# TensorE's stage order and PSUM banks in a windowed-attention and convolution kernel: keys ahead of the projection, y turned in the second slot

**Profile.** One profiled execution on the slowest core, in us unless ns is written; L12 is line 12 of the kernel. 1 busy time (PEld: TensorE's weight loads), 2 busy tenths in 40 slices (PEclk: granted clock), 3 DMA queues, 4 the chain that ended last, 5 costly groups with the idle time before them and its releaser, 6 DMA issues.

```text
span 1741.7 us, 52800 instructions
## 1 busy us (share of the span) xinstructions
PE 1428.9 (82%) x21430; PEld 905.7 (52%) x21430; DVE 1197.4 (69%) x2103; ACT 1098.6 (63%) x1920; POOL 890.9 (51%) x842
## 2 busy tenths in 40 slices
PE   5588888887988888878797888888798888888786
PEld 2255555554665555555465555555456555555455
DVE  4377788766667788767556877876665776776644
ACT  0277777766467777767446777776645777777534
POOL 0266666654106666666113766665510667667400
PEclk8599999988899999999799999998889999999998
DMA  9013322211562222211354223221146211110265
GB/s 219 5 30 83 84 71 69 57 39 39 113 188 76 65 65 69 69 40 40 88 120 152 67 78 84 73 61 39 31 106 177 75 38 37 38 37 22 50 129 170
DMA packets 95213, 134.49 MB, mean 77 GB/s; under 512 B 18808, under 2 KB 68184, under 8 KB 94168
## 3 DMA queue, kind: packets, MB, share of 16 engines
q1 hardware_dynamic: 87656, 126.85, 28.3%
q10 hardware_dynamic: 7408, 5.61, 1.5%
HBM read 78.02 MB, written 27.70 MB: 61 GB/s over the span
## 4 chain that ended last, share of the span: by engine, by line
PE 35%; ACT 17%; POOL 16%; issue 16%; DVE 8%; SPq 4%; DMA 3%; POOLq 0%; ACTq 0%; DVEq 0%
PE ps_qk L1085 8%; POOL area L389 7%; POOL area L394 5%; ACT v L508 5%; ACT area L524 4%; PE ps_t L1229 4%; POOL xn L405 3%; PE ps_s L1053 3%; PE ps_qk L1036 3%; PE ps_o L1079 3%; PE ps_qk L1032 3%; PE ps_vy L1042 2%; ACT kk L498 2%; ACT q L490 2%; PE ps_qk L1229 2%
## 5 line engine op out<-in xcount | busy, mean ns | idle before, releaser
L389 POOL TENSOR_TENSOR area<-area,mx 128x768 f32<-128x768 f32 x256 | 376.8, 1472 | 299.3 <-DVE mx L793 299.3
L394 POOL TENSOR_TENSOR area<-area,rc 128x768 f32<-128x768 f32 x256 | 376.7, 1471 | 126.0 <-DVE rc L801 119.6
L513 ACT ACTIVATE area<-area 128x768 f32<-128x768 f32 x256 | 215.2, 841 | 134.2 <-POOL area L389 134.0
L788 DVE TENSOR_TENSOR area<-ps_s,bias 128x768 f32<-128x768 f32 x256 | 238.7, 932 | 61.0 <-PE ps_s L1053 58.6
L498 ACT ACTIVATE kk<-ps_qk,qkb,qkm 96x512 f32<-96x512 f32 x256 | 184.2, 768 | 143.2 <-PE ps_qk L1036 143.2
L806 DVE SCALAR_TENSOR_TENSOR area<-xn,gst,ps_qk 96x512 f32<-96x512 f32 x125 | 92.9, 743 | 251.5 <-PE ps_qk L1085 251.5
L1053 PE MATMUL ps_s<-kk,q 32*64 32x128 f32 x6144 | 178.5, 285 | 105.3 <-ACT kk L498 102.9
L797 DVE TENSOR_REDUCE sm<-area 128x12 f32<-128x768 f32 x256 | 241.9, 945 | 11.2 <-ACT area L513 10.4
L793 DVE TENSOR_REDUCE mx<-area 128x12 f32<-128x768 f32 x256 | 242.8, 948 | 4.6
L1053 PEld LDWEIGHTS ps_s<-kk,q 32*64 32x64 f32 x6144 | 115.9, 134 | 237.2 <-issue 122.2
L1066 PE MATMUL ps_t<-idn,area 128*128 128x128 f32 x1536 | 223.6, 283 | 10.1 <-issue 6.7
(11 more groups left out here) (147 smaller groups left out, 1847.3 us busy)
## 6 DMA issues: line engine op xcount, KB each, us to landing
x<-x SPq DMA_DIRECT2D x64, 408.0 KB, 4.9
out<-x SPq DMA_DIRECT2D x60, 384.0 KB, 4.9
slab<-in_x SPq DMA_DIRECT2D x32, 576.0 KB, 7.1
chunk<-in_x SPq DMA_DIRECT2D x96, 192.0 KB, 2.4
area<-toep SPq DMA_DIRECT2D x96, 128.0 KB, 3.3
slab<-toep SPq DMA_DIRECT2D x80, 128.0 KB, 3.2
slab<-in_x SPq DMA_DIRECT2D x32, 192.0 KB, 6.3
x<-in_x SPq DMA_DIRECT2D x4, 768.0 KB, 18.9
```

The lines of the kernel that those rows point to most:

```text
L389: nc.gpsimd.tensor_tensor(s[i % 4], s[i % 4], mx[i % 4][:].unsqueeze(2).broadcast_to([P, GH, N]), ALU.subtract).then_inc(s_sub, 1)
L394: nc.gpsimd.tensor_tensor(s[i % 4], s[i % 4], rc[i % 4][:].unsqueeze(2).broadcast_to([P, GH, N]), ALU.mult).then_inc(s_p, 1)
L513: nc.scalar.activation(s[i % 4], s[i % 4], ACT.Exp).then_inc(s_exp, 1)
L788: tt(s[i % 4].rearrange("p (e j a) k -> p e j (a k)", e=2, a=2), ps_s[:, :, 0:2 * P].rearrange("p j (e n) -> p e j n", e=2), term, ALU.add ...
```

**Timings so far.**

| what | value |
|---|---|
| median of 3 runs | 1744.95 us (1743.49 to 1744.96) |
| the profiled execution's own time | 1743.63 us |
| its span in the profile | 1741.7 us |
| TensorE matmuls busy | 1428.9 us (82%) |
| VectorE busy | 1197.4 us (69%) |
| ScalarE busy | 1098.6 us (63%) |
| GpSimd busy | 890.9 us (51%) |
| mean granted TensorE clock | 0.95 of full speed |

**Computes.**

```python
xs = roll(x, (-4, -4)); xw = windows_of_8x8(xs)          # (windows, 64, 96)
q, k, v = split(xw @ qkv_w.T + qkv_b)                    # 6 heads of 16
attn = softmax((q * SCALE) @ k.T + bias + MASK)          # 64 x 64 per window and head
out = roll(unwindow((attn @ v) @ proj_w.T + proj_b), (4, 4))
...
x = x + L0_conv_ref(_gn(x), ...)                         # the attention above
x = x + L1_conv_ref(_gn(x), ...)                         # taps from pooled means, then depthwise 7 x 7
```

**Change tried.** TensorE's order within a unit becomes: first slot turning of the probabilities, scores, keys, projection, attention; second slot turning of the probabilities, turning of y, scores, values, queries, attention. The values go to ps_qk, where the keys are; the queries go to ps_vy, where the projection and the turned y are. ScalarE, VectorE and GpSimd follow: the square of y, the copy of y into x1 move to the second slot, y is finished behind the maxima, values are copied out ahead of queries, and GpSimd subtracts the maxima first in both slots. The stretch between two samples is put in a matching order (not shown in full).

```diff
@@ GpSimd, row
-                        if h == 1 and left >= AHEAD:
+                        if left >= AHEAD:
                             sub_max(i + AHEAD, n + AHEAD)
...
                             mult(i + AHEAD - 1, n + AHEAD - 1)
-                        if h == 0 and left >= AHEAD:
-                            sub_max(i + AHEAD, n + AHEAD)
@@ ScalarE, row
                         evac_pt(n)
+                        if h == 1 and not start:
+                            square(b, r if k > 0 else r - 1, (k - 1) % KU)
                         if not (last and i + AHEAD - 1 >= 2 * KU):
                             exp(i + AHEAD - 1, n + AHEAD - 1)
                         if h == 0:
-                            if not start:
-                                square(b, r if k > 0 else r - 1, (k - 1) % KU)
                             if not (last and k >= 2):
                                 evac_k(ua + 2, k % 2)
                         else:
...
+                            if not (last and k == KU - 1):
+                                evac_v(ua + 1, (k + 1) % 2)
                             if not (last and k >= 1):
                                 evac_q(ua + 3, (k + 1) % 2)
-                            if not (last and k == KU - 1):
-                                evac_v(ua + 1, (k + 1) % 2)
@@ VectorE, row
-                        if h == 0:
-                            if not start:
...
-                                finish_y(b, r if k > 0 else r - 1, (k - 1) % KU)
-                            if left >= AHEAD - 1:
-                                row_sum(i + AHEAD - 1, n + AHEAD - 1)
-                                invert(i + AHEAD - 1, n + AHEAD - 1)
-                        if left >= AHEAD:
-                            add_bias(ahead, n + AHEAD, edge, int(bottom))
...
-                        if h == 0 and not start:
+                        if h == 1 and not start:
...
                             evac_y(b, r if k > 0 else r - 1, (k - 1) % KU)
                         if left >= AHEAD:
+                            add_bias(ahead, n + AHEAD, edge, int(bottom))
...
+                        if left >= AHEAD:
                             row_max(ahead, n + AHEAD)
+                        if h == 0 and not start:
...
+                            finish_y(b, r if k > 0 else r - 1, (k - 1) % KU)
...
-                        if h == 1 and left >= AHEAD - 1:
+                        if left >= AHEAD - 1:
                             row_sum(i + AHEAD - 1, n + AHEAD - 1)
                             invert(i + AHEAD - 1, n + AHEAD - 1)
@@ TensorE: banks
-            def queries(ua, i, k, bank=ps_qk):
+            def queries(ua, i, k, bank=ps_vy):
-            def val(ua, k):
+            def val(ua, k, bank=ps_qk):
-            def project(ua, k, bank=ps_qk):
+            def project(ua, k, bank=ps_vy):
@@ TensorE, row
                         transpose(i, n, DENSE if early or (last and k >= 2) else 0)
-                        if h == 0 and not start:
-                            if not (last and k >= 2):
-                                pe.wait_ge(s_qk, 2 * (ua + 2) + 1)
-                            project(ua - 1, (k - 1) % KU)
+                        if h == 1 and not start:
+                            turn(ua - 1)
...
                             scores((h + AHEAD) % 2, n + AHEAD, ua + u, (k + u) % 2)
...
                         if h == 0:
-                            attend(h, n, ua, k % 2)
+                            if not (last and k >= 2):
+                                pe.wait_ge(s_v, ua + 1)
+                                keys(ua + 2, k % 2, (k + 2) % KU)
                             if not start:
-
-                                pe.wait_ge(s_v, ua + 1)
-                                turn(ua - 1)
-                            if not (last and k >= 2):
+                                if (k0 == 2 and i == 4) or (last and k >= 2):
+                                    pe.wait_ge(s_y, ua - 1)
+                                project(ua - 1, (k - 1) % KU)
+                        else:
+                            if not (last and k == KU - 1):
+                                pe.wait_ge(s_qk, 2 * (ua + 3) if not (last and k >= 2) else 2 * UNITS * (b + 1))
+                                val(ua + 1, (k + 1) % KU)
+                            if not (last and k >= 1):
                                 if not start:
-                                    pe.wait_ge(s_yc, ua)
-                                keys(ua + 2, k % 2, (k + 2) % KU)
-                        else:
-                            if not (last and k >= 1):
+                                    pe.wait_ge(s_y, ua)
                                 queries(ua + 3, (k + 1) % 2, (k + 3) % KU)
-                            if not (last and k == KU - 1):
-
-                                if start:
-                                    pe.wait_ge(s_v, 1)
-                                else:
-                                    pe.wait_ge(s_y, ua)
-                                val(ua + 1, (k + 1) % KU)
-                            attend(h, n, ua, k % 2)
+                        attend(h, n, ua, k % 2)
```

More of the change, by code:

```diff
@@ L485, in gn_square, with evac_q @@
                 nc.scalar.activation(gch[:], means, ACT.Square).then_inc(s_gnsqd, 1)
-            def evac_q(ua, i, bank=ps_qk):
+            def evac_q(ua, i, bank=ps_vy):
                 act.wait_ge(s_qkmm, 2 * ua + 1)
@@ L500, in evac_k, with evac_v @@
                 last.then_inc(s_qk, 1)
-            def evac_v(ua, i):
+            def evac_v(ua, i, bank=ps_qk):
                 act.wait_ge(s_vmm, ua + 1)
                 for a in range(2):
-                    src = ps_vy[N * a:N * (a + 1), 0:UW * VH].rearrange("k (w d) -> k w d", d=HD)
+                    src = bank[N * a:N * (a + 1), 0:UW * VH].rearrange("k (w d) -> k w d", d=HD)
                     dst = v[i][N * a:N * (a + 1), :, :].rearrange("k w (j a d) -> k (w j) a d", a=2, d=HD)
@@ L569, in head @@
                 square(b - 1, ROWS - 1, KU - 1)
+                evac_v(ua + 1, 1)
+                evac_pt(2 * ua + 1)
                 moments_sqrt(b - 1)
-                evac_pt(2 * ua + 1)
                 evac_k(ua + 2, 0)
+                mean_rows(b - 1)
+                evac_ot(ua, 0)
                 evac_q(ua + 3, 1)
-                mean_rows(b - 1)
-                evac_v(ua + 1, 1)
-                evac_ot(ua, 0)
                 exp(3, 2 * ua + 3)
@@ L685, in _ @@
             for i in range(2):
-                evac_q(i, i)
+                evac_q(i, i, ps_qk)
                 evac_k(i, i)
                 if i == 0:
-                    evac_v(0, 0)
+                    evac_v(0, 0, ps_vy)
             for i in range(AHEAD - 1):
                 exp(i, i)
-            evac_q(2, 0)
+            evac_q(2, 0, ps_qk)
             sample(0, False)
@@ L801, in invert, with finish_y @@
                 nc.vector.reciprocal(rc[i % 4][:], sm[i % 2][:]).then_inc(s_rec, 1)
-            def finish_y(b, r, k, bank=ps_qk):
+            def finish_y(b, r, k, bank=ps_vy):
                 dve.wait_ge(s_ymm, UNITS * b + KU * r + k + 1)
@@ L838, in row @@
                             evac_y(b, 0, 0)
-                        if h == 0:
-                            if not start:
-                                if k0 == 2 and i == 4:
-                                    dve.wait_ge(s_sqr, UNITS * b + 1)
-                                finish_y(b, r if k > 0 else r - 1, (k - 1) % KU)
-                            if left >= AHEAD - 1:
-                                row_sum(i + AHEAD - 1, n + AHEAD - 1)
-                                invert(i + AHEAD - 1, n + AHEAD - 1)
-                        if left >= AHEAD:
-                            add_bias(ahead, n + AHEAD, edge, int(bottom))
-                        if stats and six and i == 6:
-                            gn_variance(b + 1, gn_link[0])
-                        if h == 0 and not start:
+                        if h == 1 and not start:
                             if isinstance(r, int) and (r, k) == (1, 1):
@@ L856, in row @@
                         if left >= AHEAD:
+                            add_bias(ahead, n + AHEAD, edge, int(bottom))
+                        if stats and six and i == 6:
+                            gn_variance(b + 1, gn_link[0])
+                        if left >= AHEAD:
                             row_max(ahead, n + AHEAD)
+                        if h == 0 and not start:
+                            if k0 == 2 and i == 4:
+                                dve.wait_ge(s_sqr, UNITS * b + 1)
+                            if last and k >= 2:
+                                dve.wait_ge(s_sqr, ua - 1)
+                            finish_y(b, r if k > 0 else r - 1, (k - 1) % KU)
                         if stats and final and i == 0:
@@ L885, in attention @@
                 if last:
+                    dve.wait_ge(s_sqr, UNITS * (b + 1) - 1)
```

(50 more changed lines are left out.)

**After the run.** Faster: a run takes 12.6% less time than it did.

The changed kernel takes 1525.91 us (median of 4 runs, 1524.17 to 1527.94) against 1744.95 us: 219 us less, a ratio of 0.874 with a 95% interval from 0.8725 to 0.876. The forecast was 1637 us, with 1590 to 1705 as the range; the gain came out twice as large.

What follows compares the result with a forecast made beforehand. TensorE was taken as closest to full (25.07 of 30 us), VectorE next (24.15). A unit falling 0.9 us to 9.4, over about 120 units, gives 108 us: 1745 - 108, about 1637 us, range 1590 to 1705.

Steps and rivals of the forecast that it cites:

- Both waits go nearly altogether: TensorE's waits for ScalarE ahead of projection and second slot's scores, 85.6 and 102.9 us, were expected to nearly vanish.
- The projection's copy has 1.7 us more, since scores and keys run first: On TensorE, scores and keys ahead of the projection give ScalarE's copy of the attended values some 1.7 us more.
- Not all of it will come back; a unit at 9.4 us: Of 188.5 us of TensorE waits only part returns: 0.9 us less a unit, 108 us over about 120 units.
- VectorE, at 24.15 of 30 us, would hold units back: VectorE has about 8.2 us of work a unit, more where it also takes the next sample's moments.
- turning y and the queries had little slack: Both now wait for VectorE's two steps on y, in places with only some tenths of a microsecond of slack.
- no loop longer than some 8.6 us: Walking a unit in the new order, no engine's list seemed to close a loop longer than TensorE's own work.
- Slower, if y is late for its turning, 1780 us: y's turning precedes second scores; late y slips both groups, 0.3 us more a unit, 1780 us; chance of slower 0.09.

**Why the forecast had the right way and half the size.**

**The main cause.** TensorE's two stops in a unit of attention, for ScalarE's copies ahead of the projection and of the second slot's scores, are gone: 188.5 us of wait before, 3.8 after. This is 184.7 of the 219 us. The new lists of the other three engines did not do it without GpSimd's, nor GpSimd's without theirs: the lists had to fit each other. VectorE's list counts as well, as 52 us came back when, with the projection early, VectorE finished y first; what ScalarE's new order is worth by itself no run shows. Put back alone, GpSimd's subtraction behind its multiplying cost 163 us, the projection ahead of scores and keys 120, the keys behind the attention 60, and the turning of y in the first slot 39. These add up to more than the gain, so they are not shares of it: each step that comes late holds up the same unit. In the other direction, GpSimd's new order alone in the kernel before made it 507 us slower.

**"Both waits go nearly altogether": right.** They went from 102.9 and 85.6 us to 3.0 and 0.8. For the keys the reason given was also right: in one unit of the changed kernel's trace some 2.5 us of other TensorE work (3 in the forecast) stands between keys and scores, and the copy of the keys takes 1.44 us and ends 1.0 us ahead of the scores that need it; with only turnings between keys and scores, 65.6 us of wait came back.

**"The projection's copy has 1.7 us more, since scores and keys run first": not why that wait closed.** With the projection back ahead of both it waited only 4.0 us for ScalarE, and in that unit of the changed kernel's trace the copy ends at 210.68 us, ahead of the turning of the probabilities (210.77) behind which the projection used to stand. The forecast stopped at the engine that the row named. One step further back, in the kernel before, ScalarE's copies stood behind an exponential that had waited 1.06 us for GpSimd's subtraction, 134.0 us in the whole run; the change lets GpSimd subtract first, and 3.3 us are left. With GpSimd's old order alone put back the exponential waited 271.0 us and TensorE 132.1 us ahead of the keys. The projection's later place does count (120 us lost without it), but in large part through VectorE: it lets the scores come first, so that bias and maximum are done when y is to be finished, and with y finished first on VectorE 52 of the 120 us came back. The other 68 us are not settled.

**"Not all of it will come back; a unit at 9.4 us": the step that failed.** The forecast took 0.9 us off a unit, 108 us in all. In the stretches read from the traces a unit went from 10.33 to 8.32 us, TensorE's own work; 219 us over 120 units is 1.8 us a unit. The reason given was that VectorE, at 24.15 of 30 us, would hold units back (8.3 us of a unit of 10.33, not the forecast's 8.2), and that turning y and the queries had little slack. VectorE fitted: it is busy 28.51 to 29.11 of 30 us and TensorE 29.48 to 29.96 in the same windows, and the waits on y are 1.0 and 7.3 us. With 0.31 us a unit more of TensorE work alone, the kernel lost 29 us of a possible 40, so the pace is for the most part TensorE's. The forecast had itself walked through the new lists and found no loop longer than some 8.6 us; the 0.8 us put on top of that had no row behind it, and over 120 units they are 96 of the 111 us by which the forecast missed.

**What came on top of the waits.** The span shrank by 218.2 us (1741.7 to 1523.5), of which TensorE's idle time is 195.9 (312.8 to 116.9) and its busy time 22.3 (1428.9 to 1406.6), for the same 21,430 matmuls. Where these 22.3 us come from was not settled: with the keys alone put back, and 65.6 us of wait with them, TensorE is busy 1407.6 us, and with GpSimd's order alone put back 1428.7. The Trainium skill, Perfetto Trace Analysis, section Identifying the Most-Contended Engine, says that the matmul row's occupancy is no good measure of the distance to the limit, because pipelined instructions look smaller in the trace; the trace agrees so far as the same matmuls are busy 1428.9 us in one order and 1406.6 in the other.

**"Slower, if y is late for its turning, 1780 us": did not happen.** The turning waits 1.0 us in all. The danger was real in part: turned in the first slot it waited 41.2 us, and with the projection early, so that bias and maximum of late scores came ahead of finishing y, 39.7 us.

**What to carry to other kernels.**

Follow a wait back past the engine that the row names, to the step that was late first; here a stop of TensorE for ScalarE began with GpSimd. Where every engine runs its list in order, price a new order on all lists at once: the same reordering of GpSimd was worth 163 us in the matched lists and cost 507 in the old ones. Where the walk through the lists closes at one engine's own work and the others fit beside it, take that as the likeliest time; here the walk gave 8.6 us a unit and the trace 8.32.

**What was not expected of the hardware.**

Pauses of TensorE of about 1 us twice a unit left the granted clock at 1.00 in the kernel before; a pause of about 2 us a unit, beside one of 0.9 us, did not. Three consecutive stretches of the kernel before with GpSimd's new order alone, the first ending with such a pause and the second beginning at the queries (window, its length, busy us of PE, PEld, DVE, ACT and POOL, granted clock, DMA share, GB/s):

```profile
215.66:219.87 4.21, 1.50 (x31) 1.02 (x29) 4.03 (x6) 2.98 (x4) 2.42 (x4) 1.00 0.16 46
219.87:227.35 7.48, 7.48 (x67) 4.50 (x67) 1.97 (x4) 3.69 (x6) 4.24 (x3) 0.54 0.08 27
227.35:229.78 2.43, 2.43 (x55) 1.62 (x55) 2.19 (x5) 0.91 (x3) 0.00 (x0) 1.00 0.00 0
```

TensorE is busy 1.50 of 4.21 us at a clock of 1.00, then without a break at 0.54, near the lower of its two levels (1.2 of 2.4 GHz), and then at 1.00 again. Its busy time in the whole run rises from 1428.9 to 1784.7 us, 355.8 us, so most of the 507 us lost is slower work behind the pauses and not the pauses themselves. The Trainium skill, TensorE: Matmul & The Clock Gate, section What's actually happening, says of the clock that "the default state is throttled, and activity releases the throttle"; the trace agrees, with 0.54 behind the pause and 1.00 once TensorE had worked on without one. The length of a pause alone does not sort the runs: with the projection early and the queries ahead of the values, pauses of 0.35 and 1.31 us in a unit were followed by 7.05 us at 0.57, while with GpSimd's order alone put back a pause of 1.20 us in each of the two units read left the clock at 1.00. What decides it was not tested.
